# Attention feeding two mixtures of experts on one core: first scores sooner, row maxima stored ahead of later loads, the order of the attention pieces written out, and GpSimd zeros above the diagonal in place of mask matmuls

**Profile.** How to read it: one execution, slowest core, us unless ns; L and a number is a source line. 1 busy time by engine, 2 the same in 40 slices (tenths; PEclk the granted TensorE clock), 3 DMA queues, 4 the chain that set the end, 5 groups by cost and what they waited for, 6 DMA issues and landing times.

```text
span 371.3 us, 8628 instructions
## 1 busy us (share of the span) xinstructions
PE 281.1 (76%) x3005; PEld 193.1 (52%) x3005; DVE 263.1 (71%) x689; ACT 187.7 (51%) x407; POOL 134.9 (36%) x191
## 2 busy tenths in 40 slices
PE   2947699888979976488999999999609193699700
PEld 2545354444435534488887666666409152488600
DVE  4687888778796786879876777777485785378403
ACT  7533068766777850466644444444563134357402
POOL 8820302112122148643543222222210476047760
PEclk9965569999999895599999999999855679599965
DMA  4169925643759523714882110100030011412114
GB/s 134 50 203 289 283 60 167 215 160 116 225 161 329 175 71 101 251 34 154 253 257 85 33 30 29 31 23 16 24 110 12 28 46 41 107 44 56 44 39 169
DMA packets 25563, 43.25 MB, mean 116 GB/s; under 512 B 4567, under 2 KB 16934, under 8 KB 25394
## 3 DMA queue, kind: packets, MB, share of 16 engines
q0 software_dynamic: 9072, 28.94, 24.1%
q1 hardware_dynamic: 16018, 13.43, 12.7%
q10 hardware_dynamic: 432, 0.33, 0.4%
HBM read 27.19 MB, written 15.40 MB: 115 GB/s over the span
## 4 chain that ended last, share of the span: by engine, by line
PE 44%; DVE 17%; POOL 11%; DMA 10%; issue 9%; ACT 7%; SPq 1%; ACTq 1%; POOLq 0%; DVEq 0%
PE pair L1242 9%; POOL y_rows L802 6%; POOL x_slots L746 4%; DMA y_rows<-y_sb,id_lead 4%; PE bank L1110 4%; PE bank L1263 3%; PE pair L1212 3%; DVE mA L1574 2%; PE bank L1085 2%; PE bank L1106 2%; PE pair L1052 2%; ACT p_ring L874 2%; PE bank L1252 2%; DMA back<-y_rows 2%; PE bank L1093 2%
## 5 line engine op out<-in xcount | busy, mean ns | idle before, releaser
L721 POOL DMA_DIRECT2D w_ring<-in_L_ffn_W_dram x24 | 18.0, 753 | 102.6 <-DVE w_sb L1506 86.9
L893 ACT ACTIVATE h<-pair,cols 128x128 f32<-128x128 f32 x108 | 30.8, 374 | 41.4 <-PE pair L1212 33.3
L874 ACT ACTIVATE p_ring<-bank 128x512 f32<-128x512 f32 x80 | 43.8, 599 | 15.4 <-PE bank L1093 15.0
L746 POOL DMA_INDIRECT x_slots<-sent,slot x32 | 35.6, 1112 | 31.6 <-DVE slot L1828 19.4
L786 POOL DMA_INDIRECT y_rows<-y_sb,id_now x19 | 20.5, 1077 | 58.1 <-DVE y_sb L1722 33.0
L1242 PE MATMUL pair<-w_sb,h 128*128 x180 | 41.3, 379 | 0.0
L1574 DVE TENSOR_REDUCE mA<-pair 128x2 f32<-128x768 f32 (+1 forms) x32 | 34.2, 1085 | 8.1 <-PE pair L1058 8.1
L1506 DVE SCALAR_TENSOR_TENSOR w_sb<-w_ring,w_sb 128x1024 f16<-128x1024 f32 x24 | 29.2, 1217 | 0.2 <-ACT w_sb L848 0.2
L893 ACT ACTIVATE h<-bank,cols 128x128 f32<-128x128 f32 x76 | 21.8, 368 | 14.1 <-PE bank L1227 6.8
L1242 PEld LDWEIGHTS pair<-w_sb,h 128*128 128x128 f16 x180 | 17.6, 98 | 17.9
L1052 PE MATMUL pair<-kr,qr 51*128 51x128 bf16 (+3 forms) x128 | 23.6, 348 | 4.1 <-DVE mA L1574 2.6
(11 more groups left out here) (314 smaller groups left out, 648.2 us busy)
## 6 DMA issues: line engine op xcount, KB each, us to landing
w_ring<-in_L_ffn_W_dram POOLq DMA_DIRECT2D x24, 512.0 KB, 4.9
x_slots<-w_sb POOLq DMA_DIRECT2D x8, 516.0 KB, 5.1
fc_sb<-in_L_ffn_c_fc_dram POOLq DMA_DIRECT2D x4, 512.0 KB, 5.3
cp_sb<-in_L_ffn_c_proj_dram POOLq DMA_DIRECT2D x4, 512.0 KB, 6.4
back<-y_rows SPq DMA_DIRECT2D x8, 256.0 KB, 3.4
kr<-k_rows SPq DMA_DIRECT2D x16, 108.0 KB, 3.0
qr<-q_rows SPq DMA_DIRECT2D x16, 96.0 KB, 2.8
x_slots<-w_sb POOLq DMA_DIRECT2D x1, 1290.0 KB, 8.1
```

Of the source, the lines that this page charges most:

```text
L746: pool.indirect_dma_start(dst, bass.IndirectOffsetOnAxis(ap=slots[:, k, b, r:r + 1], axis=0), row.bitcast(F16) if dst is x0_d else row, No ...
L874: act.activation(p_ring[:, w % P_RING, 0:width], bank(4 + v % 3)[:, 0:width], ACT.Exp).then_inc(exp_done, 1)
L893: ins = act.activation(to[:, c * P:(c + 1) * P], got[:, c * P:(c + 1) * P], ACT.Gelu, bias=cols[:, bass.ds(e * HC + (bias_row + c), 1)], s ...
```

**Timings so far.**

- median of 3 runs: 371.51 us (367.05 to 371.9)
- the profiled execution: 373.07 us, span 371.3 us, mean granted clock 0.855
- PE busy: 281.1 us, 76% of the span
- DVE busy: 263.1 us, 71%
- ACT busy: 187.7 us, 51%
- POOL busy: 134.9 us, 36%
- first matmul of a first-pass score: starts at 32.62 us
- mask matmuls of the second pass (L1093): from 48.1 to 132.8 us

**Computes.**

```python
# x: (2, 512, 128); 16 heads of 8; T = 512; one image row (cond) stands ahead of the keys
def L0_cond(word, img, mask, ...):
    q, k_word, v_word = split(word @ c_attn_w + c_attn_b, 3)
    k = concat([img @ uk_w.T + uk_b, k_word]); v = concat([img @ uv_w.T + uv_b, v_word])
    scores = q @ k.T / sqrt(8)                      # per head
    scores = where(kj <= qi + 1, scores, -10000.0)  # causal, the image key always seen
    attn = softmax(scores + mask)
    return (attn @ v) @ c_proj_w + c_proj_b
def L0_ffn(x):   # 8 experts, top 2 by x @ expert_tokens.T, MLP 128 -> 512 -> 512 -> 128 with gelu
    ...
def L1_cond(E, y, weight):
    w = weight * y / sqrt(128); w = w * rsqrt(sum(w * w, axis=in) + 1e-8)   # per batch
    return einsum('boi,bil->bol', w, E.reshape(b, in, img))
def L1_ffn(x):   # 8 experts, top 2 with a capacity of 320, MLP 128 -> 512 -> 128
    ...
x = x + L0_ffn(L0_cond(x, cond, mask))
x = x + L1_ffn(L1_cond(x, cond))
```

**Change tried.**

- The second pass has no mask matmuls. After the exponentials of a pair of units, GpSimd writes zeros above the diagonal in the diagonal blocks of the two `p_ring` tiles (`cut`, `affine_select`), and the products with the values wait for that.
- The order of the pieces within a group's turn is written out (`FIRST_ORDER`) in place of an even merge; the product with the image's values is a chunk of its own, so there are 4 chunks a group instead of 3, and the last stands in the next turn.
- Ahead of the attention, the preparation of `wc_sb` moves from VectorE to GpSimd and ScalarE; its scaling and transposes move behind the attention. The first scores no longer wait for it, nor for `simg` or `vimg_bd`.
- The rows of group 2 are loaded ahead of the stores of batch 1, and the maxima of group n are stored after the loads of group n + 2 rather than n + 4.
- The weight loads of GpSimd stand in one list with its zeroing, and the splits of the weights stand at other places in the order.

```diff
+NC = 4
 
 
...
         groups = B * NG
 
-        def a_pieces(n):
-            out = [("score", n, t, pair) for t in range(KC) for pair in range(1 if t < 2 else PAIRS)
-                   ] if n < groups else []
-            if 1 <= n <= groups:
-                out.insert(3 if n < groups else 0, ("maxT", n - 1))
-            return out
-
         def chunk_units(c):
 
             return [k + 1 for k, u in enumerate(UNITS) if u[0] == c]
 
-        def b_pieces():
-
-            out = [[] for _ in range(groups + 1)]
-            for at_chunk in range(groups * NC + 1):
-                n, c = divmod(at_chunk, NC)
-                if at_chunk < groups * NC:
-                    units = ([0] if c == 0 else []) + chunk_units(c)
-                    out[n] += [("s", n, k) for k in units]
-                if at_chunk:
-                    out[n] += [("pv", *divmod(at_chunk - 1, NC))]
-            out[groups - 1] += out.pop()
+        LAST_PV = NC - 1
+        FIRST_ORDER = (
+            ("score", 0, 0), ("s", 0), ("s", 1), ("s", 2), ("score", 1, 0), ("pv", LAST_PV), ("s", 3), ("s", 4),
+            ("score", 2, 0), ("pv", 0), ("s", 5), ("s", 6), ("maxT",), ("score", 2, 1), ("pv", 1), ("s", 7),
+            ("s", 8), ("score", 3, 0), ("s", 9), ("s", 10), ("score", 3, 1), ("pv", 2))
+
+        def both_passes(n):
+
+            order = list(FIRST_ORDER)
+            if n == 1:
+                order.remove(("maxT",))
+                order.insert(order.index(("score", 1, 0)) + 1, ("maxT",))
+            out, m = [], n - LAG
+            for kind, *arg in order:
+                if kind == "score" and n < groups:
+                    out.append(("score", n, *arg))
+                elif kind == "maxT" and 1 <= n < groups:
+                    out.append(("maxT", n - 1))
+                elif kind == "s" and m >= 0:
+                    out.append(("s", m, *arg))
+                elif kind == "pv" and m >= 0:
+                    of = m - 1 if arg[0] == LAST_PV else m
+                    out += [("pv", of, *arg)] if of >= 0 else []
             return out
...
-        by_group = b_pieces()
         schedule = []
         for n in range(groups + LAG):
-            first = a_pieces(n) if n < groups + 1 else []
-            if n >= groups:
-                first = first + tail(0)[(n - groups) * TAIL_CUT:(n - groups + 1) * TAIL_CUT]
-            schedule += merged(first, by_group[n - LAG] if n >= LAG else [])
+            second = both_passes(n)
+            if n < groups:
+                schedule += second
+                continue
+            if n == groups + LAG - 1:
+                second.append(("pv", groups - 1, LAST_PV))
+            first = [("maxT", n - 1)] if n == groups else []
+            first += tail(0)[(n - groups) * TAIL_CUT:(n - groups + 1) * TAIL_CUT]
+            schedule += merged(first, second)
...
 
             n, k = divmod(w, NU)
-            return n * NC + UNITS[k][0]
...
         in_units = W3_AT
-        high_at = [6 + 7 * n if n < 8 else 60 + 4 * (n - 8) for n in range(in_units)]
-        low_at = [v + 3 for v in high_at]
+        early_tiles = [(0, 5), (1, 0), (1, 7), (2, 5), (3, 0), (3, 7), (4, 5), (5, 5)]
+        high_at = [s_index(*at) for at in early_tiles] + [64 + 7 * n // 2 for n in range(in_units - len(early_tiles))]
+        low_at = [s_index(n, 5 if k == 0 else 8) for n, k in early_tiles] + [v + 2 for v in high_at[len(early_tiles):]]
         in_tail = {("on", B - 1, 0): in_units, ("aT", B - 1): in_units + 1, ("route", B - 1): in_units + 2}
         in_blocks = {0: W3_AT + HC, 1: W3_AT + HC + 1, 2: W3_AT + HC + 2, 3: W3_AT + HC + 3, 4: W3_AT + HC + 4}
-
...
@@ -543,17 +547,18 @@
             sp.wait_ge(filled, 2)
             sp.wait_ge(trimmed, 1)
             rows_stored(0)
-            load_rows(0)
-            load_rows(1)
+            for n in range(3):
+                load_rows(n)
             store_parts(1)
-            load_rows(2)
+            store_max(0)
             load_rows(3)
+            store_max(1)
             rows_stored(1)
             sp.wait_ge(trimmed, 2)
             for n in range(NG, groups):
                 load_rows(n)
-                store_max(n - NG)
-            for n in range(groups - NG, groups):
+                store_max(n - 2)
+            for n in range(groups - 2, groups):
                 store_max(n)
 
...
             place_mask(0)
+            pool.wait_ge(vimg_done, 1)
+            pool.wait_ge(trimmed, 1)
+            pool.tensor_scalar(vplace, place, vimg[:, 1:2], None, ALU.mult).then_inc(vplace_ready, 1)
             pool.wait_ge(filled, 4)
+            pool.wait_ge(vplace_ready, 2)
             trim(1)
             place_mask(1)
+            pool.wait_ge(cond_in, 48)
+            pool.wait_ge(trimmed, 2)
+            for b in range(B):
+                step(pool.tensor_tensor(wc_sb[:, b, :], lw_sb, cond_bc[:, b, :], ALU.mult))
+                pool.tensor_scalar(wc_sb[:, b, :], wc_sb[:, b, :], float(D) ** -0.5, None, ALU.mult
+                                   ).then_inc(wc_made, 1)
+            pool.wait_ge(squared, B)
+            pool.tensor_scalar(nrm[:, :, 1], nrm[:, :, 0], 1e-8, None, ALU.add).then_inc(var_ready, 1)
 
             def load_weights(n):
...
             pool.wait_ge(qk_in[2], 64)
-            for n in range(W_RING):
+            load_weights(0)
+            pool.wait_ge(qk_in[3], 64)
+            load_weights(1)
+            pool.wait_ge(qk_in[NG], 64)
+            for n in range(2, W_RING):
                 load_weights(n)
             x0_clear = x0_d.rearrange("(h p n w) c -> h p n (w c)", h=X0_PARTS, p=P, w=CLEAR_RUN)
...
-                    clear(n - W_RING)
+            loaded = W_RING
+            for piece in schedule:
+                if piece[0] != "s":
+                    continue
+                _, n, k = piece
+                if k and k % 2 == 0:
+                    cut(n, k - 1)
+                if s_index(n, k) - 2 in low_at:
+                    load_weights(loaded)
+                    if loaded - W_RING < N_CLEAR:
+                        clear(loaded - W_RING)
+                    loaded += 1
             pool.wait_ge(zero_out, 16 * N_CLEAR)
             pool.wait_ge(slot_ready, 1)
             for k in range(2):
                 dispatch(0, k, slot0, x0_d, sent0)
-            for n in range(by_count[0], min(by_count[1], W_TILES)):
+            for n in range(loaded, min(W_RING + in_units + len(in_tail), W_TILES)):
                 load_weights(n)
             pool.wait_ge(slot_ready, 2)
             pool.wait_ge(again_ready, 1)
             for k in range(2):
                 dispatch(1, k, slot0, x0_d, sent0)
-            for n in range(by_count[1], W_TILES):
...
@@ -839,6 +875,10 @@
                 act.wait_ge(mid_ready, n + 1)
                 act.copy(part[:, n, 1, 0:w], res[:, i, 0:w]).then_inc(act_step, 1)
 
+            for b in range(B):
+                act.wait_ge(wc_made, b + 1)
+                act.activation(sq_sb, wc_sb[:, b, :], ACT.Square, accum_out=nrm[:, b, 0:1]).then_inc(squared, 1)
+                act.wait_ge(squared, b + 1)
             act.wait_ge(var_ready, 1)
             act.activation(nrm[:, :, 2], nrm[:, :, 1], ACT.Sqrt).then_inc(sqrt_ready, 1)
 
...
+            def spread_vimg(b):
+
                 pe.wait_ge(vplace_ready, b + 1)
+                pe.wait_ge(qkv_ready, b + 2)
                 for g in range(NG):
-                    ins = mm(bank(3)[:, g * P:(g + 1) * P],
+                    ins = mm(bank(5 + b)[:, g * P:(g + 1) * P],
                              hsel[:, g * G:(g + 1) * G, :].rearrange("p h c -> p (h c)"),
                              vplace[:, g * G:(g + 1) * G, :].rearrange("p h c -> p (h c)"),
                              start=True, stop=True)
                 ins.then_inc(vimg_done, 1)
+
+            spread_vimg(0)
             pe.wait_ge(kbd_ready, 1)
             for b in range(B):
                 pe.wait_ge(qkv_ready, 2 * b + 1)
                 for t in range(KC):
                     at_c = (b * KC + t) * H
-                    ins = mm(bank(2)[:, at_c:at_c + H], q32[:, b, t * P:(t + 1) * P], kimg_bd[:, b, :],
+                    ins = mm(bank(4)[:, at_c:at_c + H], q32[:, b, t * P:(t + 1) * P], kimg_bd[:, b, :],
                              start=True, stop=True)
             ins.then_inc(simg_done, 1)
-            pe.wait_ge(wc_ready, 1)
-            pe.wait_ge(vimg_ready, B)
-            for b in range(B):
-                ins = tr(bank(3)[:, b * P:(b + 1) * P], wc_sb[:, b, :], ident[:, :])
-            ins.then_inc(wcT_done, 1)
...
 
                 v = s_index(n, first)
                 units = [spans(first)[0], spans(first + 1)[0]]
+                last_span = len(units[0]) - 1
                 for at_span in range(len(units[0])):
                     for i in range(2):
                         j, kc, at = units[i][at_span]
                         rows = slice(HALF * i, HALF * i + USED)
```

(147 more changed lines are left out.)

10 lines of the change are left out of this document (removed).

**Estimate beforehand.** No single engine was taken as the bound; without mask matmuls, VectorE and ScalarE. 8 us from turns plus 3 to 4 in front, less some for later stores, made about 11 us: 361 us, range 353 to 369.

**Effect.** The kernel now needs 2.9% more time.

The changed kernel takes 382.72 us (median, 377.85 to 383.83), the kernel before 369.85 us in the same comparison: a ratio of 1.0286, 95% interval 1.0227 to 1.0344. It is slower by 2.9%, where 361 us was forecast. Executions of one kernel differ by up to 3%, with a lower granted clock in the longer ones, so every ratio here compares the faster executions of two kernels, while the medians are of all of them. The profiled execution has a span of 381.0 us against 371.3.

What follows compares the result with a forecast made beforehand.

Steps and rivals of the forecast that it cites:

- The start of the first scores: In front of the attention: the first score, at 32.62 us before, can start at about 29, 3 to 4 us sooner.
- the later stores: Later stores of batch 1 were to take back some of the 3 to 4 us won in front; no size given.
- The strongest way to the other side: GpSimd awaits VectorE's low parts before weight loads, zeroing comes late, products stall; 1 us slower turns give 380 us; chance 0.10.
- The ordinary turns: Attention turns fall from about 10.6 to about 9.6 us, 1 us less in each of 8 or 9: 8 us.
- Its shares of a turn: Without mask matmuls, a turn of about 10.6 us needs some 6.6 us of TensorE, 8.4 of VectorE, 8.0 of ScalarE.
- The price of the zeroing: On GpSimd, 2,048 columns a group in 7 instructions: 4.5 us beside its 2.6, busy yet within the turn.
- The last two groups: Given no term of their own; counted among the 8 or 9 turns, each expected to be 1 us shorter.

**Why the prediction was wrong.**

In this section a turn runs from the image score of one group (the product with the image's key, the first piece of its second pass) to that of the next. The six turns are those of groups 0 to 5, in which first scores of later groups stand between the pieces. The last stretch runs from the image score of group 6 to the transposes of `o_sb` that follow group 7's last product; no first scores are left in it. In the kernel before, the six turns took 65.0 us and the last stretch 23.9; in the changed kernel 69.6 and 32.0.

The prediction said 361 us, 11 us less than before; the change made the kernel slower by 2.9% (1.0227 to 1.0344). The main cause is a chain of waits at the start of the attention. GpSimd, which had only loaded weights there, now also has to zero what TensorE needs next, and the change put two waits for rows of later groups in front of that work. GpSimd stood until 53.45 us for the rows of group 4; their load stood on the sync queue behind the store of the maxima of group 1, which VectorE had only ready at 47.5 us. TensorE waited 8.2 us for the first zeroing. With those two waits taken out, and nothing else, the kernel took 372.33 us instead of 382.72, a ratio of 1.0032 (0.9985 to 1.0079) to the kernel before where it had been 1.0286. So this chain is most of the measured loss. It is about half of the 22 us between forecast and result: without it the kernel was still 11 us over the 361 that were forecast, mainly because the last two groups took longer where they were to take less.

**The start of the first scores.** Forecast: 3 to 4 us sooner. Measured: 32.62 to 27.24 us, 5.4 sooner, of which 0.8 came back before the first second pass. Right, and a little too small. The forecast looked for harm from the later stores; it did not follow what else had been queued behind them.

**The strongest way to the other side.** Forecast with a chance of one in ten: GpSimd waits in order for something else, the zeroing comes late, and products and exponentials stall behind it. The kind of harm was right. The wait was misnamed: it was not VectorE's low parts but DMA landings of rows, once, ahead of the loop. It stands in the diff in plain sight (`qk_in[NG]` ahead of `load_weights(2)`), and the step that failed is this one: the zeroing was counted as 4.5 us a group that fit within the turn, with products that stand later in the order, and the two waits added ahead of it on the same engine were put at nothing, without a reason. They were 18.9 us of GpSimd's time, and TensorE stood 8.2 us behind them.

**The ordinary turns.** Forecast: 1 us less in each turn, because TensorE loses 2.3 us of mask matmuls. Measured: groups 1 to 5 took 50.4 us instead of 54.5, 0.8 us less a turn. The size was close, the reason was not borne out, so that part of the forecast came near by luck. (Its shares of a turn were also taken as half of 20 us, while the turn was put at 10.6: by 10.6 they are 7.1, 8.9 and 8.5 us for TensorE, VectorE and ScalarE and not 6.6, 8.4 and 8.0, which leaves less to win.) With the two waits out, adding the mask matmuls to the zeroing made six turns 61.8 us instead of 60.9, and the whole kernel 0.3 us longer by the medians: the matmuls were worth 0.15 us a turn, for TensorE's work there was hidden. With mask matmuls and no zeroing six turns took 64.6 us, near the 65.0 of before, so the written-out order alone did not shorten them either; without both they took 63.8. The turns are shorter where there is zeroing: groups 1 to 5 took 50.4 to 51.2 us in the four kernels with full zeroing there, and 54.5, 54.3 and 54.1 in the three without. Part of this may be the clock: in those five turns it was 0.97 with mask matmuls alone and 0.91 with neither. But it was 1.00 in the kernel before, whose turns are as long. Another candidate is the store of the maxima, which the next image score waits for. The timeline with mask matmuls and no zeroing:

```profile
79.86 0.71 POOL L739 DMA_DIRECT2D w_ring<-in_L_ffn_W_dram  x1 [6.12 <-DVE w_sb L1554]
79.91 1.46 SPq L545 DMA_DIRECT2D qr<-mrow  x2
...
82.47 0.71 POOL L739 DMA_DIRECT2D w_ring<-in_L_ffn_W_dram  x1 [1.33 <-DVE w_sb L1554]
...
86.07 0.41 PE L1108 MATMUL bank<-qr,kr 128*64 128x512 bf16 x2 [1.92 <-DMA qr<-mrow]
```

and with zeroing:

```profile
79.44 1.47 SPq L544 DMA_DIRECT2D qr<-mrow  x2
...
80.01 0.73 POOL L733 DMA_DIRECT2D w_ring<-in_L_ffn_W_dram  x1
...
82.86 0.73 POOL L733 DMA_DIRECT2D w_ring<-in_L_ffn_W_dram  x1
...
84.36 0.41 PE L1104 MATMUL bank<-qr,kr 128*64 128x512 bf16 x2 [0.70 <-DMA qr<-mrow]
```

The image score came 6.2 us after the store's issue in the one and 4.9 in the other. Both have two weight loads beside the store; without zeroing they are issued 0.6 and 0.9 us sooner, counted from the store's issue. This does not explain the kernel before: its turns are as long as those without zeroing, and TensorE waited for this store only 0.8 us in all of them. What shortens the turns stays open.

**The price of the zeroing.** Forecast: 4.5 us a group on GpSimd, within the turn. Measured: 29.6 us for 8 groups, 3.7 each; an instruction over 256 columns takes 0.41 us alone. The forecast took 0.6 us for it, from 398 ns for 128 columns. With the zeroing cut to 8 columns a block GpSimd's zeroing in the six turns fell from 20.8 to 8.0 us and the turns by 2.1 us (60.9 to 58.8), so most of it is hidden within the turn, as the forecast said.

**The last two groups.** Forecast: turns like the others, 1 us less each. This is the second step that failed. There are no first scores left there to stand between the pieces, and TensorE, in its fixed order, waits for ScalarE and then GpSimd before each product. The stretch took 32.0 us instead of 23.9 in the changed kernel, and 29.8 with the two waits in front taken out. That the cause is the hand-over, and not the matmuls taken off TensorE, was shown by four kernels, all without the two waits in front: with zeroing the stretch took 29.8 us without mask matmuls and 30.0 with them, without zeroing 24.1 and 24.6. The granted clock was 0.86 and 0.89 in the two with zeroing and 1.00 in the two without, with and without mask matmuls alike. With zeroing alone it fell to half at 115.7 and at 129.4 us, both times while TensorE stood idle for the zeroing (113.8 to 116.1 and 128.2 to 130.1):

```profile
114.58 1.45 POOL L770 TENSOR_SCALAR_AFFINE_SELECT p_ring<-p_ring 128x256 f32<-128x256 f32 x2 [2.40 <-ACT p_ring L910]
...
116.08 1.90 PE L1138 MATMUL bank<-p_ring,v_sb 128*9 128x384 f32 x16 [2.30 <-POOL p_ring L770]
...
130.12 1.90 PE L1138 MATMUL bank<-p_ring,v_sb 128*9 128x384 f32 x16 [1.88 <-POOL p_ring L770]
```

The clock can fall without such a wait too: in the kernel before it was 0.93 in this stretch. Each of these clocks is of one execution. Between zeroing alone and neither way of masking, with nearly the same matmuls, TensorE was idle 3.0 us more and busy 2.8 us more, so about half of the loss is waiting and half is work at the lower clock. With zeroing of 8 columns a block the stretch still took 29.3 us; the zeroing in it fell only from 8.8 to 5.4 us, because some of its instructions wait out a VectorE operation (see below), so how much of the loss hangs on their length was not fully separated from the hand-over itself. With mask matmuls in these two groups alone, zeroing in the others and the two waits out, the stretch took 24.6 us and the kernel 363.45 us, a ratio of 0.9814 (0.9745 to 0.9882).

So 363 us was within reach of the same ideas; what the forecast missed were the two places where GpSimd's new work came late or stood in a chain with nothing beside it. In the trace without the chain in front, 9.6 us won (5.4 at the start, 4.2 in six turns) met 8.1 us lost (2.2 between the first score and the first image score, 5.9 in the last stretch). This trace is the shortest of its kernel's ten executions; by the medians (372.33 against 370.81 us) the kernel was 1.5 us slower than the one before, not faster.

**What to carry to other kernels.**

When an engine that only fetched ahead is given work that others wait for, read its queue from the top: a wait that only paced its loads becomes a wait of the whole kernel, and what it waits for may stand on another queue behind results of the very work that is held up. Work taken off an engine pays only where that engine is what the stage waits for; test it by putting it back beside the new way. A hand-over through a third engine is cheap while there is independent work to stand between and dear in the last turns, which can keep the old way.

**What the runs showed of the hardware.**

Zeroing 256 columns of f32 took GpSimd 0.41 us in most instructions; of the 48 in the changed kernel five took 1.09 to 1.46 us. Each of the five began up to 0.4 us after a VectorE operation that reads two tiles of SBUF (the one that makes the low part of a weight tile, 1.2 to 1.3 us), and ended 0.2 to 0.3 us after that one's end. Five that began 0.1 to 0.2 us ahead of such an operation took 0.40 to 0.41 us. From the timeline of the changed kernel:

```profile
133.76 1.22 DVE L1547 SCALAR_TENSOR_TENSOR w_sb<-w_ring,w_sb 128x1024 f16<-128x1024 f32 x1
133.78 1.46 POOL L774 TENSOR_SCALAR_AFFINE_SELECT p_ring<-p_ring 128x256 f32<-128x256 f32 x1 [2.07 <-ACT p_ring L914]
...
138.79 0.77 POOL L774 TENSOR_SCALAR_AFFINE_SELECT p_ring<-p_ring 128x256 f32<-128x256 f32 x2 [1.64 <-ACT p_ring L914]
```

The zeroing started at 133.78, just behind the low part of 133.76, took 1.46 us and ended 0.26 us after it; the two of 138.79, with small VectorE operations beside them, took 0.77 together. The Trainium skill states in "GPSIMD Engine Reference", section Key points, that GpSimd shares its SBUF interfaces with VectorE, with contention when a VectorE instruction has two SBUF inputs. This trace agrees: both inputs of the low part are in SBUF.

A store of 6 KB of maxima took 3.93 and 4.00 us to land in the chain of the changed kernel and 4.76 in that of the kernel before, more than a third of a turn for 6 KB.
